# Second attention on one core: query tiles in two groups that share one accumulator bank

## The edit

The query tiles form two sides, (0, 3, 4, 7) and (1, 2, 5, 6), and the queries lie in this order in memory. A chunk is one side by one key tile: 8 for the first side, 7 for the second, alternating. The values get two stationary tiles of 128 columns for each key tile: one with values and ones in columns 0 to 63 and zeros behind, the other the reverse. Both sides add into one bank, and heads alternate between two banks. Each side has five probability tiles, and the weighing is done in three bursts (key tiles 0 and 1, 2 and 3, 4 to 7, the last in the next head). One ScalarE copy takes the bank to a staging tile, and four DMAs from the sync queue bring its rows to their places. The DMAs that stack the queries and carry the maxima move from GpSimd's queue to the sync queue, the gathers are spread over six heads, and all four pieces of the second group's normalising come in the next sequence instead of two.

```diff
-        v1 = sb("v1", [P, NT, P])
-        prob = [sb(f"prob{n}", [P, BANK]) for n in range(3)]
+        v1 = sb("v1", [P, NT, 2, P])
+        prob = [[sb(f"prob{side}{n}", [P, BANK]) for n in range(RING)] for side in range(2)]
+        stage = [sb(f"stage{n}", [P, BANK]) for n in range(2)]
...
-        chunks = [(half, t) for half in range(HALVES) for t in range(PER * (half + 1))]
+        tiles_of = ((0, 3, 4, 7), (1, 2, 5, 6))
+        chunks = [(side, t) for t in range(NT) for side in range(2) if t <= max(tiles_of[side])]
...
+        def first_column(side, t):
+            return sum(i < t for i in tiles_of[side]) * P
+        WEIGH_AT = {5: (0, (0, 1)), 9: (0, (2, 3)), 1: (1, (4, 5, 6, 7))}
-        TILES_AT = {1: (0, 1), 2: (2, 3), 3: (4, 5), 4: (6,), 5: (7,)}
+        TILES_AT = {1: (0, 1), 2: (2,), 3: (3,), 4: (4, 5), 5: (6,), 6: (7,)}
+        GATHER_AT = {0: (0, 1), 1: (2,), 2: (3,), 3: (4, 5), 4: (6,), 5: (7,)}
-        SCORES_AT = {0: (0, 1, 2), 1: (3, 4), 2: (5,), 3: (6,), 4: (7,)}
-        MAX_AT = 6
+        SCORES_AT = {0: (0, 1), 1: (2,), 2: (3,), 3: (4,), 5: (5,), 6: (6,), 7: (7,)}
+        MAX_AT = 8
...
+            def unstage(b, h):
+                wait_alone(sp, o_used, PRIMED + HEADS * b + h + 1)
+                rows = slice(h % PER * HD, (h % PER + 1) * HD)
+                for side in range(2):
+                    cols = slice(side * BANK, (side + 1) * BANK)
+                    for r, dst in enumerate((att, sums), 2 * side):
+                        sp.dma_start(dst[rows, h // PER, cols], stage[h % 2][r * HD:(r + 1) * HD, :]).then_inc(att_in[h % 2], 16)
...
-                off = max(0, t - PER * half) * P
-                nc.tensor.matmul(O[half][:, off:], v1[:, t, :], prob[c % 3][:, off:], start=(t == 0), stop=True,
-                                 skip_group_check=(t > 0)).then_inc(pv_ps, 1)
+                for t in rows:
+                    for side in range(2):
+                        if (side, t) not in chunks:
+                            continue
+                        pe.wait_ge(ex, PRIMED + NCH * n + chunks.index((side, t)) + 1)
+                        off = first_column(side, t)
+                        nc.tensor.matmul(O[h % 2][:, off:], v1[:, t, side, :],
+                                         prob[side][(PER_SIDE[side] * h + t) % RING][:, off:], start=(t == 0 and side == 0),
+                                         stop=True, skip_group_check=(t > 0 or side > 0)).then_inc(pv_ps[side], 1)
...
-                        weigh(b, h, c)
+                        if c in WEIGH_AT and h >= WEIGH_AT[c][0]:
+                            weigh(b, h - WEIGH_AT[c][0], WEIGH_AT[c][1])
+                weigh(b, HEADS - 1, WEIGH_AT[1][1])
...
-                nc.scalar.activation(att[rows, h // PER, cols], O[half][:HD, :], ACT.Copy)
-                nc.scalar.activation(sums[rows, h // PER, cols], O[half][HD:2 * HD, :], ACT.Copy).then_inc(o_used, 1)
+                nc.scalar.activation(stage[h % 2][:], O[h % 2][:], ACT.Copy).then_inc(o_used, 1)
...
                 if earlier:
-                    normalise(b - 1, 1, 2)
+                    normalise(b - 1, 1, 0)
...
+                if earlier:
+                    normalise(b - 1, 1, 1)
...
                 if earlier:
+                    normalise(b - 1, 1, 2)
                     normalise(b - 1, 1, 3)
...
-                    if h == HEADS - 1:
-                        normalise(b, 1, 0)
-                        normalise(b, 1, 1)
```

More of the change, by code:

```diff
@@ L1302, in heads_phase @@
     CHECK = ffn_weights.shape[1] // (batches * HEADS)
+    RING = 5
     SCALE = float(D) ** -0.5
@@ L1362, in heads_phase @@
         names = ("const_in setup padded x1_in rows_ready x2_done res_done t_ps t_hi t_lo kv_ps kv_sb k_hi k_lo v_ps "
-                 "v_done q_ps q_hi q_lo s_ps mx nm_ps nm_hi nm_lo st_ps ex pv_ps o_used att_done pr_ps z_done chain x3_done "
+                 "v_done q_ps q_hi q_lo s_ps mx nm_ps nm_hi nm_lo st_ps ex o_used att_done pr_ps z_done chain x3_done "
                  "x3_st st_done stA_done "
@@ L1366, in heads_phase @@
         (const_in, setup, padded, x1_ld, rows_ready, x2_done, res_done, t_ps, t_hi, t_lo, kv_ps, kv_sb, k_hi, k_lo, v_ps,
-         v_done, q_ps, q_hi, q_lo, s_ps, mx, nm_ps, nm_hi, nm_lo, st_ps, ex, pv_ps, o_used, att_done, pr_ps, z_done, chain,
+         v_done, q_ps, q_hi, q_lo, s_ps, mx, nm_ps, nm_hi, nm_lo, st_ps, ex, o_used, att_done, pr_ps, z_done, chain,
          x3_done, x3_st, st_done, stA_done, check_hi, compared, miss_done, total_ps, flag_done) = (sem(n) for n in names)
@@ L1371, in heads_phase @@
         q_in = [sem(f"q_in{n}") for n in range(QB)]
+        att_in = [sem(f"att_in{n}") for n in range(2)]
+        pv_ps = [sem(f"pv_ps{side}") for side in range(2)]
         check_in = [sem(f"check_in{n}") for n in range(2)]
@@ L1378, in heads_phase @@
         PADDED = 3 + 2 * HALVES
-        chunks = [(half, t) for half in range(HALVES) for t in range(PER * (half + 1))]
+        tiles_of = ((0, 3, 4, 7), (1, 2, 5, 6))
+        TILE = tiles_of[0] + tiles_of[1]
+        PLACE = [TILE.index(i) for i in range(NT)]
+        chunks = [(side, t) for t in range(NT) for side in range(2) if t <= max(tiles_of[side])]
         NCH = len(chunks)
-        TILES_AT = {1: (0, 1), 2: (2, 3), 3: (4, 5), 4: (6,), 5: (7,)}
+        PER_SIDE = [sum(side == n for side, _ in chunks) for n in range(2)]
+        def first_column(side, t):
[3 more added lines that the diff above has]
+        GATHER_AT = {0: (0, 1), 1: (2,), 2: (3,), 3: (4, 5), 4: (6,), 5: (7,)}
         NORMALISE_AT = 6
-        SCORES_AT = {0: (0, 1, 2), 1: (3, 4), 2: (5,), 3: (6,), 4: (7,)}
-        MAX_AT = 6
+        SCORES_AT = {0: (0, 1), 1: (2,), 2: (3,), 3: (4,), 5: (5,), 6: (6,), 7: (7,)}
+        MAX_AT = 8
         ROWS_AT = {0: 0, 1: 1}
@@ L1429, in store, with stack, max_in @@
                 sp.dma_start(tokens(x3_out, b), out_row[:]).then_inc(x3_st, 16)
+            def stack(b, h, earlier=True):
+                if h >= QB:
+                    wait_alone(sp, st_ps, PRIMED + NCH * (HEADS * b + h - QB + 1))
+                elif earlier:
+                    wait_alone(sp, st_ps, PRIMED + NCH * (HEADS * (b - 1) + QB * (HEADS_IN[h] - 1) + h + 1))
+                rows = slice(h % PER * HD, (h % PER + 1) * HD)
+                for r, part in enumerate((q4_hi, q4_hi, q4_lo)):
+                    sp.dma_start(q_rows[h % QB][r * HD:(r + 1) * HD, :].bitcast(F32),
+                                 part[rows, h // PER, :].bitcast(F32)).then_inc(q_in[h % QB], 16)
+            def max_in(b, h):
+                n = HEADS * b + h
+                for r, (row, ready) in enumerate(((nmT_hi, nm_hi), (nmT_lo, nm_lo))):
+                    wait_alone(sp, ready, PRIMED + n + 1)
+                    sp.dma_start(q_rows[h % QB][3 * HD + r:3 * HD + r + 1, :].rearrange("o (t q) -> o t q", q=P).bitcast(F32),
+                                 row[:].bitcast(F32)).then_inc(nm_in[h % QB], 16)
+            def unstage(b, h):
+                wait_alone(sp, o_used, PRIMED + HEADS * b + h + 1)
+                rows = slice(h % PER * HD, (h % PER + 1) * HD)
+                for side in range(2):
+                    cols = slice(side * BANK, (side + 1) * BANK)
+                    for r, dst in enumerate((att, sums), 2 * side):
+                        sp.dma_start(dst[rows, h // PER, cols], stage[h % 2][r * HD:(r + 1) * HD, :]).then_inc(att_in[h % 2], 16)
             def sequence(b, earlier, more):
+                if not earlier:
+                    sp.wait_ge(q_lo, PRIMED + 1)
+                    stack(b, 0, False)
+                    stack(b, 1, False)
                 if more:
@@ L1434, in sequence @@
                     sp.dma_start(x1[:], tokens(x1_in, b + 1)).then_inc(x1_ld, 16)
+                max_in(b, 0)
                 for h in range(HEADS):
@@ L1440, in sequence @@
                     sp.dma_start(checked[:, h % 2], ffn_weights[:, bass.ds(n * CHECK, CHECK)]).then_inc(check_in[h % 2], 16)
+                    if h + 2 < HEADS:
+                        if h + 2 == PER:
+                            wait_alone(sp, q_lo, PRIMED + KD * b + 2)
+                        stack(b, h + 2, earlier)
+                    if h:
+                        unstage(b, h - 1)
                     if earlier and h == 3:
                         store(b - 1)
+                    if h + 1 < HEADS:
+                        max_in(b, h + 1)
+                    elif more:
+                        wait_alone(sp, q_lo, PRIMED + KD * (b + 1) + 1)
+                        stack(b + 1, 0)
+                if more:
+                    stack(b + 1, 1)
+                unstage(b, HEADS - 1)
             each_sequence(sp, sequence)
@@ L1446, in _, with gather @@
             sp.wait_ge(x3_st, PRIMED + 16 * batches)
+            for n in range(QB):
+                sp.wait_ge(nm_in[n], 32 * of_head(batches - 1, HEADS - QB + (n - HEADS) % QB))
         @block.gpsimd
         def _(pool):
```

(134 more changed lines are left out.)

2 lines of the change are left out of this document (1 added, 1 removed).

## The computation

```python
def _L1_attn_ref(x, Wk, Wv, Wq, Wp, bp):
    scale = c ** (-0.5)                        # c = 256
    k = x @ Wk                                 # [b, t, 32]
    v = x @ Wv
    q = jnp.einsum('btc,qcd->bqtd', x, Wq)     # 8 heads
    wei = jnp.einsum('bqtd,bsd->bqts', q, k) * scale
    wei = jnp.where(causal, wei, -jnp.inf)
    wei = jax.nn.softmax(wei, axis=-1)
    out = jnp.einsum('bqts,bsd->btqd', wei, v).reshape(b, t, -1)
    return out @ Wp + bp
```

## The kernel as it stood

| what | us |
|---|---|
| median of 3 runs | 2265.51 (2261.78 to 2266.82) |
| profiled execution's own time | 2262.59 |
| its span in the trace | 2260.9 |
| TensorE matmul busy in the span | 1931.5 (85%) |
| VectorE busy | 1276.3 (56%) |
| ScalarE busy | 711.2 (31%) |
| GpSimd busy | 427.3 (19%) |

### Profiler output for the unedited kernel

The page is one execution under the profiler, slowest core; times in us unless marked ns, Lnnn a source line. Parts: engine busy times, 40 slices in busy tenths (PEclk is TensorE's granted clock), DMA queues, the critical chain, the costliest instruction groups (busy, mean ns, idle before and its releaser), DMA issues. The chain is left out here.

```text
span 2260.9 us, 32665 instructions
## 1 busy us (share of the span) xinstructions
PE 1931.5 (85%) x10598; PEld 1543.1 (68%) x10599; DVE 1276.3 (56%) x2884; ACT 711.2 (31%) x1302; POOL 427.3 (19%) x404
## 2 busy tenths in 40 slices
PE   5988718888888992997997998984999999999996
PEld 4877618888888992555555555543778788788785
DVE  2566526666666566577676677563355355355353
ACT  2332202222222321453552553544222122122121
POOL 0033342222222003412312302101011011011010
PEclk9989859999999996999998999996999999999998
DMA  4112232222222113212321311205200000000000
GB/s 149 57 68 81 69 114 94 74 75 74 74 77 77 40 43 120 76 44 62 88 60 37 95 32 41 73 7 173 74 19 10 10 19 10 9 19 10 10 10 11
DMA packets 75538, 129.13 MB, mean 57 GB/s; under 512 B 9265, under 2 KB 58673, under 8 KB 73777
## 3 DMA queue, kind: packets, MB, share of 16 engines
q1 hardware_dynamic: 51040, 70.76, 9.7%
q0 software_dynamic: 14336, 47.50, 7.1%
q10 hardware_dynamic: 10064, 9.70, 1.2%
HBM read 80.49 MB, written 34.60 MB: 51 GB/s over the span
## 5 line engine op out<-in xcount | busy, mean ns | idle before, releaser
L1591 PE MATMUL mO<-mprob,mv 128*128 128x512 f32 (+3 forms) x768 | 333.3, 523 | 4.5 <-ACT mprob L1718 4.3
L1718 ACT ACTIVATE mprob<-mST 128x512 f32<-128x512 f32 (+3 forms) x384 | 183.3, 490 | 302.7 <-PE mST L1576 214.2
L1248 ACT ACTIVATE eh<-epsH,ebias 128x256 f32<-128x256 f32 x288 | 136.8, 475 | 407.0 <-PE epsH L1212 352.7
L192 PE MATMUL fmm<-fha,fh 128*128 128x512 f32 x1024 | 244.6, 398 | 12.1 <-ACT fh L287 6.6
L1853 DVE TENSOR_REDUCE mnmax<-mS 128x1 f32<-128x128 f32 (+7 forms) x256 | 188.0, 756 | 108.2 <-PE mS L1554 107.7
L192 PE MATMUL fmm<-fhb,fh 128*128 128x512 f32 x1024 | 242.0, 396 | 1.7 <-ACT fh L287 1.7
L1573 PE MATMUL mST<-mq_rows,mk_rows 128*128 128x512 f32 (+3 forms) x384 | 239.9, 635 | 3.0 <-DMA mq_rows<-mnmT_lo 3.0
L192 PEld LDWEIGHTS fmm<-fha,fh 128*128 128x128 f32 x1024 | 192.2, 189 | 64.5 <-ACT fh L287 7.1
L192 PEld LDWEIGHTS fmm<-fhb,fh 128*128 128x128 f32 x1024 | 191.5, 188 | 48.3 <-ACT fh L287 2.2
L327 ACT ACTIVATE fg<-fmm,fscl 128x512 f32<-128x512 f32 x128 | 88.0, 688 | 385.2 <-PE fmm L192 385.2
L277 POOL TENSOR_TENSOR fha<-fg,fha 128x512 fp32r<-128x512 f32 x64 | 82.5, 1290 | 603.9 <-ACT fha L297 603.9
(11 more groups left out here) (277 smaller groups left out, 4092.9 us busy)
## 6 DMA issues: line engine op xcount, KB each, us to landing
first_expert<-expert_weights_dram POOLq DMA_DIRECT2D x8, 2048.0 KB, 8.0
mchecked<-ffn_weights_dram SPq DMA_DIRECT2D x32, 352.0 KB, 3.0
fstaged<-ffn_weights_dram SPq DMA_DIRECT2D x20, 512.0 KB, 3.9
ex<-slots_dram SPq DMA_DIRECT2D x37, 256.0 KB, 2.6
results_dram<-ey ACTq DMA_DIRECT2D x37, 256.0 KB, 2.1
mq_rows<-mq_hi POOLq DMA_DIRECT2D x64, 128.0 KB, 2.6
axs<-xT_dram SPq DMA_DIRECT2D x4, 1024.0 KB, 7.1
axin<-x_dram SPq DMA_DIRECT2D x4, 1024.0 KB, 6.2
```

What stands on the lines that cost most here:

```text
L192: last = nc.tensor.matmul(ps, w, rhs[q][:, k, :], start=(k == 0 and q == 0), stop=(k == K - 1 and q == parts - 1))
L1248: nc.scalar.activation(h[:, m % 4], psH[m % 4][:], ACT.Relu, bias=bias[:, b, m:m + 1]).then_inc(h_act, 1)
L1591: nc.tensor.matmul(O[half][:, off:], v1[:, t, :], prob[c % 3][:, off:], start=(t == 0), stop=True, skip_group_check=(t > 0)).then_inc(pv_p ...
L1718: nc.scalar.activation(prob[c % 3][:, off:], ST[c % 2][:, off:], ACT.Exp).then_inc(ex, 1)
```

## Timing with the edit

New time over old: 1.066, so slower.

| | before | after |
|---|---|---|
| median, us | 2266.16 (4 runs, 2261.78 to 2267.24) | 2415.31 (4 runs, 2412.47 to 2416.53) |
| ratio | 1 | 1.066 (95% interval 1.0642 to 1.0679) |
| span of the profiled execution, us | 2260.9 | 2410.1 |
| TensorE matmul busy, us | 1931.5 | 1981.1 |

The change costs 149.15 us. It was forecast to cost 21. It lies in the second attention: its first score matmul starts at 900.5 us before and 897.6 us after, and the feed-forward groups of the page have the same busy times (244.6 and 244.4 us for the costliest, fmm<-fha,fh).

A forecast was written before the change was run, and what follows sets the result against it. The prediction took TensorE to bound the heads and summed +13 us for chunks, -8 for row-max waits and +16 for sequence ends to +21 us, so 2286 us, range 2245 to 2318; chances 0.34 faster, 0.08 same, 0.58 slower.

The forecast's parts named there:

- TensorE bounds the heads: In a stretch of heads of the last sequence, TensorE is busy 83.48 of 85 us at full clock.
- The change can win the row-max waits inside the heads; the bursts give back part of that; together -8 us: Inside the heads: spreading score tiles wins row-max waits of about 26 us; bursts give part back, leaving -8 instead of -26.
- The score banks: End of a head: with two score banks, bursts leave exponentials alone with short chunks, returning part of the row-max gain.
- Three more chunks cost 0.4 us per head, +13 us: Per head, 12 chunks become 15: three more score matmuls and three more weighing pairs, 0.4 us, +13 us over 32 heads.
- Two normalising pieces in the boundary and a transfer in front of them, +16 us: Sequence ends: two pieces leave the last head, behind a transfer; 3 us per three boundaries, 7 us tail, +16 us.
- The way to 2245 us: Faster side: bursts remove row-max waits entirely, fewer matmul-kind turns offset added chunks, boundary hidden; about 2245 us; faster 0.34.

## Looking back

### Why the prediction was wrong

The main cause of the 149 us is the order of work inside a head: gathering the weighing matmuls in three bursts, together with spreading the next head's scores to later chunks. Weaving the weighing again, one chunk at a time, brought the changed kernel from 2415.3 to 2352.4 us (63 us; the transposed scores of the next chunk, issued one chunk ahead as before, came back with it); putting the scores and the transpose of the maxima back at their early places as well brought it to 2320.9 (31.5 us more). From the other side, the bursts alone, put into the kernel before, took it to 2358.9 us in one run, 92 us more, with that lead of the scores kept. The two parts are not independent, so 63 and 31.5 hold for this order of undoing.

Point by point:

- *TensorE bounds the heads.* Right. Five plain heads of the last sequence had it busy for 73.24 of 74.60 us.
- *The change can win the row-max waits inside the heads; the bursts give back part of that; together -8 us.* This is the step that failed. It took a total of about 26 us of row-max waits for waits inside the heads that the change could win, and the bursts' cost to be no more than a part of that gain. The gain was not there. In five plain heads of the kernel before, TensorE never waits for a row maximum. Of the 26.4 us, 23.7 stand in five waits (5.18, 4.65, 5.19, 4.66 and 4.05 us), all in the first two heads of the three later sequences. There VectorE has other work in front of the row maxima: in the second sequence a copy of 4.48 us in the first head, and in the second head the norms of the sequence before, from 1076 to 1085 us. The first line is the only wait of TensorE that the profile lists in the five plain heads, the others are from the timeline of the second sequence:

```profile
PE mO L1591 <- ACT mprob L1718: 0.6, 4, 0.2
```

```profile
1059.79 4.48 DVE L1768 COPY mweight_now<-weight 128x8 f32 x1
...
1065.35 0.69 PE L1553 MATMUL mS<-mk_rows,mq_rows 96*128 96x384 f32 x1 [5.18 <-DVE mnmax L1853]
...
1086.50 0.69 PE L1553 MATMUL mS<-mk_rows,mq_rows 96*128 96x384 f32 x1 [4.65 <-DVE mnmax L1853]
```

After the change the same five places hold 24.4 us (27.2 in all). And the bursts brought waits that were not there: 43.4 us in front of the transpose of the maxima (5.5 before) and 32.6 us in front of the transposed scores. Per plain head, TensorE's idle time went from 0.27 to 2.42 us. Where the forecast had -8 us, undoing the order gave back about 94. The score banks were named in the prediction, but only as something that eats a gain. The full TensorE before was no property of the matmuls but of the weave: the pairs of long weighing matmuls between the short steps hid the exponentials and the row maxima. In a burst 8 to 14 weighing matmuls run in 2.4 to 3.4 us while two score banks give ScalarE two exponentials to do; between bursts only short dependent work is left.
- *Three more chunks cost 0.4 us per head, +13 us.* Right in kind and too small. With the weave and the early scores back, a plain head took 15.60 us against 14.96, and TensorE was busy 76.08 instead of 73.24 us in five heads, 0.57 us per head.
- *Two normalising pieces in the boundary and a transfer in front of them, +16 us.* Right in kind, too small, and partly in another place. The forecast gave 9 us to three boundaries and 7 us to the tail. The pieces alone, moved in the kernel before, cost 20.5 us: 7.5 in the three steps to the next sequence, 10.8 in the first heads behind them, and 1.0 in the tail. With the weave and the early scores back the changed kernel is still 57 us above before; if these costs add, 20.5 are the pieces, about 20 the chunks (0.64 us in each of 32 heads), and some 16 us stay. About 6 of these lie in the tail, which takes 60.7 us there, against 54.4 with the pieces alone and 53.4 before: TensorE waits 7.0 us in it for a normalised tile, while with the pieces alone no such wait is longer than 2.9 us. That speaks for the staging copy and its transfer. Neither they, nor the shared bank, nor the DMAs moved from GpSimd's queue to the sync queue were taken back alone, so the 16 us stay open.
- *The clock* was not in the sum at all. In the changed kernel two plain heads, each with 76 matmuls and 2.42 us of idle time, took 17.8 us at a granted clock of 1.00 and 19.4 us at 0.91. Columns below: stretch, length, busy time of PE and count, clock, DMA share, GB/s. The first line, by itself, is a head earlier: the same work as the four lines that follow it together.

```profile
1552.20:1560.20 8.00, 5.62 (x30) 1.00 0.17 46
```

```profile
1570.00:1572.00 2.00, 0.64 (x6) 1.00 1.05 348
1572.00:1574.00 2.00, 2.00 (x8) 1.00 0.17 55
1574.00:1576.00 2.00, 1.36 (x7) 1.00 0.32 53
1576.00:1578.00 2.00, 1.62 (x11) 1.00 0.33 131
1578.00:1580.00 2.00, 2.00 (x7) 0.60 0.91 197
1580.00:1582.00 2.00, 2.00 (x9) 0.55 0.00 0
1582.00:1584.00 2.00, 2.00 (x14) 1.00 0.00 0
```

After these waits the clock falls to near half, the lower of its two levels (1.2 and 2.4 GHz), right where the burst of 14 matmuls stands: 4.04 us where the same burst took 2.40 a head earlier. In the kernel before, and in the changed one with the weave and the early scores back, five plain heads of the last sequence run at 1.00. So the falls come with the waits, but the waits alone do not settle them: the head before has the same waits and the same 5.62 us of work in 8 us, and its clock stays at 1.00. The Trainium skill, "TensorE: Matmul & The Clock Gate", section "A second HAM failure mode: psum-queue depth-cycling", tells of another kernel in which TensorE idles briefly between groups of matmuls, often enough for the clock to swing between its two levels. This trace agrees in that the clock swings with no wait in that head longer than 1.36 us; why it falls in one head and not in the other stays open.

A low idle share told that TensorE was full, and was read as little to win and little to lose. It was also the sum of what the order hid: a head holds about 6 us of exponentials and as much of row maxima on other engines (183.3 and 188.0 us in 32 heads), all of which waits for TensorE and is waited for by it. The Trainium skill, "Perfetto Trace Analysis", section "Optimization Strategy", says that where the busiest engine changes over time, interleaving the regimes can help; the runs here show the same from the other end, 92 us for taking a weave apart.

The way to 2245 us that was named, fewer turns between kinds of matmul saving weight-load time, did not show: TensorE's busy time for five heads rose from 73.24 to 78.30 us.

### What to carry to other kernels

Before a total of waits is counted as a gain, ask where they stand: here 23.7 of 26.4 us stood in five places that the change did not touch, and none in a plain head. When one engine is full because long independent work stands between short dependent steps, price a regrouping by what the long work hides: for each dependence, ask which instruction of the full engine now stands in front of the wait, how long it is, and how many buffers let the other engine go on meanwhile. Deeper rings behind the exponential do not help where the ring in front of it is the short one: with twelve probability tiles and two score banks, the kernel before with bursts still waited 57.3 us for a score bank. More score banks were not tried. And moving a single step of a chain that is late moves the wait with it: with the transpose of the maxima put behind a burst, 38 us of waiting left one place and 31.8 us came up at the next, for 2422.9 us instead of 2415.3.

### What the runs showed of the hardware

The granted clock fell from 1.00 to 0.57, over 4 us, although no single wait in that head was longer than 1.36 us and TensorE was busy 5.6 of the 8 us before it fell; then it was back at 1.00. One head earlier, the same 5.6 of 8 us left it at 1.00. Heads with equal work and equal idle time thus differ by 1.6 us (17.8 and 19.4).
